# A two-pass graph product on one core: squares turned inside the ring, the last two blocks split 28 and 12 panels, and the last block's first sums added by VectorE

## The edit

The buffer `turned` is gone: each square is turned in its place in the ring, and the second product reads it there, in runs of 32 numbers that are two panels apart. A turn therefore waits until the first product has read the chunk (`a_used`), and a load waits until the second product has used the panels it overwrites (`t_used`). The first loads' order of products is kept but for one load. The last two blocks are cut into 28 and 12 panels. For the last block VectorE helps to copy y (`HURRIED`) and adds the sums of its first chunk to `h_sums` from PSUM itself (`add_first`), where ScalarE and GpSimd did so. The normalisation has five groups of 12, 8, 8, 8 and 4 panels, three of them ahead of the last products.

```diff
-    PA = NT // 2
-    CUT = [PA] * (NB - 2) + [PA + SUP] * 2
-    PW = (PA + SUP) // 2 * Q
+    CUT = [20] * (NB - 2) + [28] * 2
+    PW = max(CUT) // 2 * Q
     GA = 2
-    SLOT = GA * PA * Q
     SA = [w // (GA * Q) for w in WIDTH]
     FIRST = [2 * sum(SA[:b]) for b in range(NB + 1)]
     HALF = [0] + [b % 2 for b in range(NB - 1)]
     AT = [0, 3 * W // 8] + [0] * (NB - 2)
     COLUMN = [sum(WIDTH[:b]) for b in range(NB)]
-    R = 4
     LAST, PREV = NB - 1, NB - 2
-    FREE = FIRST[PREV] + SA[PREV]
     LATE = [(PREV, 8, 13), (LAST, 0, 8), (PREV, 13, 16), (LAST, 8, 16)]
-    NORM = [(0, 12), (12, 12), (24, 8), (32, 8)]
+    HURRIED = (0, 1, 2, LAST)
+    NORM = [(0, 12), (12, 8), (20, 8), (28, 8), (36, 4)]
+    EARLY = 3
...
-        turned = sb("turned", [P, R * SLOT])
...
-        sq_all = turned[:, 0:NT * D]
-        gz_all = turned[:, NT * D:2 * NT * D]
+        late_all = ring[:, HALF[PREV] * NT * W:]
+        sq_all = late_all[:, 0:NT * D]
+        gz_all = late_all[:, NT * D:2 * NT * D]
...
         def slot(b, k):
-            size = GA * chunk_of(b, k)[1] * Q
-            if b < PREV:
-                at = number(b, k) % R * SLOT
-            elif b == PREV and k == 3:
-                return ring[:, (HALF[LAST] * NT + NT - SUP) * W:][:, 0:size]
-            elif b == PREV and k < 8:
-                at = (0, 1, 2, 3, 0, 1, 2, 0)[k] * size
-            elif b == PREV:
-                at = (k - 8 if k < 13 else k - 11) * size
-                return first_panels(PREV)[:, at:at + size]
-            elif k < 4:
-                at = 5 * GA * (NT - CUT[PREV]) * Q + k * size
-                return first_panels(PREV)[:, at:at + size]
-            elif k < 7:
-                at = (k - 4) * size
-            elif k == 7:
-                return first_panels(PREV)[:, 0:size]
-            else:
-                at = (k - 8) * size
-                return first_panels(LAST)[:, at:at + size]
-            return turned[:, at:at + size]
-        def first_panels(b):
-            return ring[:, HALF[b] * NT * W:(HALF[b] * NT + CUT[b]) * W]
+            t, n = chunk_of(b, k)
+            at = GA * Q * (k % SA[b])
+            return panels(b)[:, t:t + n, at:at + GA * Q]
...
             def pace(b, s, h):
                 i = 2 * s + h
-                if i == 1:
-                    sp.wait_ge(t_used, FIRST[b - 2] + 7)
-                elif 2 <= i <= 6:
-                    sp.wait_ge(a_used, NS * (b - 5) + i + 4)
-                elif 7 <= i <= 9:
-                    sp.wait_ge(t_used, FIRST[b - 2] + 2 * i - 5)
-                elif i == 11:
-                    sp.wait_ge(t_used, FIRST[b - 2] + 15)
-                elif 12 <= i <= 16:
-                    sp.wait_ge(a_used, NS * (b - 4) + i - 11)
-                elif i >= 17:
-                    sp.wait_ge(t_used, FIRST[b - 1] + (4 if b == LAST and i == 18 else 2 * i - 33))
+                if i % 10 == 0:
+                    sp.wait_ge(t_used, FIRST[b - 2] + SA[b - 2] * (i // 10 + 1))
+                elif i <= 5:
+                    sp.wait_ge(a_used, NS * (b - 1) + i + 5)
+                elif i <= 9:
+                    sp.wait_ge(t_used, FIRST[b - 2] + SA[b - 2] + (2, 3, 5, 6)[i - 6])
+                elif i <= 15:
+                    sp.wait_ge(a_used, NS * b + i - 10)
+                else:
+                    sp.wait_ge(t_used, FIRST[b - 1] + (2, 3, 5, 6)[i - 16])
...
-                    if b == 3:
-                        sp.wait_ge(t_ready, FIRST[2])
-                    elif b > 3:
-                        sp.wait_ge(t_ready, FIRST[b - 2] + (SA[b - 2] if SUP * (s + 1) <= PA else 2 * SA[b - 2]))
+                    if b >= 3:
+                        sp.wait_ge(t_used, FIRST[b - 2] + (SA[b - 2] if SUP * s < CUT[b - 2] else 2 * SA[b - 2]))
...
-            for b in range(1, NB):
+            for b in range(1, LAST):
...
-            scale_z(1)
             scale_z(2)
+            scale_z(3)
...
-                    for dh in range(1 if b < 3 else 2):
+                    for dh in range(1 if b in HURRIED else 2):
...
             square_h(0)
             square_h(1)
+            square_h(2)
             root_h(0)
             root_h(1)
+            root_h(2)
+            square_z(1)
             square_z(0)
-            square_z(1)
+            square_z(2)
+            root_z(1)
             root_z(0)
-            root_z(1)
-            square_h(2)
             square_h(3)
-            root_h(2)
+            square_h(4)
+            root_z(2)
             root_h(3)
-            square_z(2)
+            root_h(4)
             square_z(3)
-            root_z(2)
+            square_z(4)
             root_z(3)
+            root_z(4)
...
             def turn(b, k):
-                n = number(b, k)
-                at = GA * Q * (k % SA[b])
-                t, panels_n = chunk_of(b, k)
-                if at == 0:
-                    for s in range(t // SUP, (t + panels_n) // SUP):
-                        landed(dve, b, s)
-                if b == LAST and k >= 8:
-                    dve.wait_ge(t_ready, FREE + 13)
-                elif b == PREV and k >= 13:
-                    dve.wait_ge(t_used, FREE + k - 10)
-                elif b == LAST and k == 7:
-                    dve.wait_ge(t_used, FREE + 2)
-                elif b == LAST and k >= 4:
-                    dve.wait_ge(t_used, FREE)
-                elif n >= FREE:
-                    dve.wait_ge(t_ready, FREE)
-                elif b == PREV and k == 3:
-                    dve.wait_ge(t_ready, FIRST[PREV])
-                elif b == PREV and 4 <= k < 7:
-                    dve.wait_ge(t_used, n - 3)
-                elif b == PREV:
-                    dve.wait_ge(t_used, n - 2)
-                elif n >= R:
-                    dve.wait_ge(t_used, n - R + 1)
-                of = panels(b)[:, t:t + panels_n, at:at + GA * Q]
-                nc.vector.transpose(slot(b, k).rearrange("p (m t i) -> p t m i", i=Q, m=GA),
-                                    of.rearrange("p t (m j) -> p t m j", j=Q)).then_inc(t_ready, 1)
+                if k % SA[b] == 0:
+                    dve.wait_ge(a_used, NS * b + sum(chunk_of(b, k)) // SUP)
+                squares = slot(b, k).rearrange("p t (m j) -> p t m j", j=Q)
+                nc.vector.transpose(squares, squares).then_inc(t_ready, 1)
...
+            def add_first():
+                dve.wait_ge(t_used, number(LAST, 7) + 1)
+                dve.wait_ge(h_added, moved(PREV, 0) + 4)
+                for g in range(4):
+                    to = sums_of(LAST, 0, g)
+                    nc.vector.tensor_tensor(to, sums_in(LAST, 0, g), to, ALU.add).then_inc(h_first, 1)
+            y_before = SA[:PREV] + [3] * 2
             for b in range(NB):
-                for k in range(2 * SA[b] if b < PREV else SA[b] if b == PREV else 0):
-                    if number(b, k) in y_after:
-                        turn_y(y_after[number(b, k)])
+                for k in range(2 * SA[b]):
+                    if k == y_before[b]:
+                        turn_y(b)
+                    if (b, k) == (LAST, 12):
+                        add_first()
                     turn(b, k)
-                    if (b, k) == (1, 3):
+                    if (b, k) == (0, 5):
...
+            invert(2)
+            scale_g(2)
+            add_c(2)
+            reduce_z(1)
             reduce_z(0)
-            reduce_z(1)
-            invert_z(0)
+            invert_z(1)
             dve.wait_ge(t_used, FIRST[NB])
-            dve.wait_ge(h_added, moved(PREV - 1, 1) + 4)
-            for k in range(2, 4):
+            for k in range(EARLY, len(NORM)):
                 t, n = NORM[k]
                 at = slice((t - CUT[LAST]) // 2, (t - CUT[LAST] + n) // 2)
                 for g in range(4):
                     last = nc.vector.tensor_tensor(to, sums_in(LAST, 1, g)[:, at], to, ALU.add)
                 last.then_inc(h_last, 1)
-            invert_z(1)
-            invert(2)
-            scale_g(2)
-            add_c(2)
+            reduce_z(2)
+            invert_z(0)
             invert(3)
             scale_g(3)
             add_c(3)
-            reduce_z(2)
+            invert_z(2)
+            invert(4)
+            scale_g(4)
+            add_c(4)
             reduce_z(3)
-            invert_z(2)
+            reduce_z(4)
             invert_z(3)
-            scale_z(3)
+            invert_z(4)
+            scale_z(4)
...
-                    if b >= 4 and t == SUP * s:
-                        mm.then_inc(a_used, 1)
-                if s == NS - 1:
-                    mm.then_inc(y_done, 1)
+                mm.then_inc(a_used, 1)
...
-                by_half = slot(b, k).rearrange("p (m t h i) -> p m h t i", m=GA, h=2, i=Q)
+                by_half = slot(b, k).rearrange("p (t h) (m i) -> p m h t i", h=2, i=Q)
...
-                    pe.wait_ge(h_added, moved(LAST, 0) + 4)
+                    pe.wait_ge(h_first, 4)
                 if k >= 2:
```

(109 more changed lines are left out.)

## The computation

```python
def ref(ego, adj, W_u, diag_u, par_u, W_i, diag_i, par_i, ln_gamma, ln_beta):   # ego 5120x64, adj 5120x5120, f32
    u = par_u[0] * par_u[1] * (diag_u[:, None] * ego_u @ W_u) + ego_u   # first 2048 rows
    i = par_i[0] * par_i[1] * (diag_i[:, None] * ego_i @ W_i) + ego_i   # other 3072 rows
    e = concatenate([u, i])
    h = adj @ (adj.T @ e)
    out = (h - mean(h)) * rsqrt(var(h) + 1e-5) * ln_gamma + ln_beta + ego
    return out
# result: layernorm(x + ref(x, ...)) over the 64 features, without gain or bias
```

## Where the time went without the edit

| | |
|---|---|
| time, median of 3 runs | 391.07 us (390.12 to 391.13) |
| the profiled execution | 390.56 us, span 388.8 us, granted TensorE clock 0.992 |
| TensorE busy (matmul) | 376.8 us, 97% |
| VectorE busy | 269.6 us, 69% |
| ScalarE, GpSimd busy | 104.1 us, 88.8 us |
| from HBM | 106.35 MB, mean 280 GB/s over the span |
| chain of waits that ended last | TensorE 86%, DMA and its issue 10%, VectorE 2% |

### Profiler output for the unedited kernel

One profiled execution on the slowest core, in us unless ns is written; L12 is line 12 of the kernel. 1 busy time (PEld: TensorE's weight loads), 2 busy tenths in 40 slices (PEclk: granted clock), 3 DMA queues, 4 the chain that ended last, 5 costly groups with the idle time before them and its releaser, 6 DMA issues.

```text
span 388.8 us, 15416 instructions
## 1 busy us (share of the span) xinstructions
PE 376.8 (97%) x7126; PEld 251.6 (65%) x7126; DVE 269.6 (69%) x276; ACT 104.1 (27%) x255; POOL 88.8 (23%) x100
## 2 busy tenths in 40 slices
PE   8989999999999999999999999999999999999991
PEld 7868766556666666666666666666666666566781
DVE  5997544665648494948557593948576584999976
ACT  2122210401250270143016102601520170025342
POOL 2300030303059311304030402213040304030432
PEclk9999999999999999999999999999999999999996
DMA  7999999999994989898898989898998999600004
GB/s 231 330 361 365 386 386 384 387 384 386 384 386 142 328 250 339 261 329 309 286 313 260 335 274 336 253 339 278 304 312 271 328 277 345 185 4 3 3 3 137
DMA packets 62582, 108.66 MB, mean 280 GB/s; under 512 B 3499, under 2 KB 16428, under 8 KB 62518
## 3 DMA queue, kind: packets, MB, share of 16 engines
q1 hardware_dynamic: 62208, 107.52, 81.8%
q10 hardware_dynamic: 310, 0.15, 0.2%
HBM read 106.35 MB, written 1.31 MB: 277 GB/s over the span
## 4 chain that ended last, share of the span: by engine, by line
PE 86%; SPq 7%; DMA 3%; DVE 2%; issue 0%; ACT 0%
PE psum L836 44%; PE psum L790 41%; SPq L354 6%; DMA ring<-in_adj_dram 3%; PE psum L854 1%; SPq L314 1%; PE psum L864 0%; DVE turned L691 0%; DVE x_all L697 0%; DVE x_all L710 0%; DVE h_sums L729 0%; SPq L301 0%; DVE y_rep L701 0%; ACT turned L509 0%; DVE y_rep L666 0%
## 5 line engine op out<-in xcount | busy, mean ns | idle before, releaser
L625 DVE STREAM_TRANSPOSE turned<-ring 128x1280 f32<-128x1280 f32 (+1 forms) x138 | 198.4, 1498 | 64.8 <-PE psum L836 64.1
L790 PE MATMUL psum<-ring,e_all 128*64 128x256 f32 (+2 forms) x1760 | 179.0, 361 | 1.0 <-DMA ring<-in_adj_dram 1.0
L790 PEld LDWEIGHTS psum<-ring,e_all 128*64 128x64 f32 x1760 | 118.9, 137 | 62.0 <-issue 11.4
L836 PE MATMUL psum<-turned,y_rep 32*64 32x320 f32 (+1 forms) x4416 | 157.9, 433 | 1.0 <-ACT y_rep L457 1.0
L836 PEld LDWEIGHTS psum<-turned,y_rep 32*64 32x64 f32 x4416 | 96.5, 132 | 57.7 <-issue 8.3
L402 POOL TENSOR_TENSOR h_sums<-h_new,h_sums 128x320 f32<-128x320 f32 (+1 forms) x72 | 61.4, 884 | 272.0 <-ACT h_new L470 272.0
L457 ACT COPY y_rep<-y_own 32x256 f32<-32x256 f32 (+2 forms) x152 | 59.5, 391 | 90.6 <-DVE y_own L635 88.8
L470 ACT COPY h_new<-psum 128x320 f32<-128x320 f32 (+1 forms) x72 | 29.3, 433 | 159.2 <-PE psum L836 139.9
L635 DVE STREAM_TRANSPOSE y_own<-psum 128x256 f32<-128x256 f32 (+2 forms) x11 | 4.6, 422 | 42.0 <-PE psum L790 42.0
L625 DVE STREAM_TRANSPOSE ring<-ring 128x1024 f32<-128x1024 f32 (+1 forms) x22 | 28.3, 1352 | 0.1
L836 PE MATMUL psum<-ring,y_rep 32*64 32x256 f32 (+1 forms) x704 | 22.5, 404 | 0.0
(11 more groups left out here) (57 smaller groups left out, 76.2 us busy)
## 6 DMA issues: line engine op xcount, KB each, us to landing
ring<-in_adj_dram SPq DMA_DIRECT2D x160, 512.0 KB, 5.4
ring<-in_adj_dram SPq DMA_DIRECT2D x10, 1024.0 KB, 14.2
ring<-in_adj_dram SPq DMA_DIRECT2D x10, 640.0 KB, 10.3
ring<-in_adj_dram SPq DMA_DIRECT2D x10, 384.0 KB, 7.2
x_all<-in_x_dram SPq DMA_DIRECT2D x5, 256.0 KB, 4.5
out_dram<-x_all SPq DMA_DIRECT2D x2, 384.0 KB, 3.3
out_dram<-x_all SPq DMA_DIRECT2D x2, 256.0 KB, 2.3
ring<-in_constants_dram ACTq DMA_DIRECT2D x1, 96.0 KB, 3.2
```

The source lines that it names most:

```text
L625: nc.vector.transpose(slot(b, k).rearrange("p (m t i) -> p t m i", i=Q, m=GA), of.rearrange("p t (m j) -> p t m j", j=Q)).then_inc(t_ready, 1)
L790: mm = pe.matmul(y_ps(b)[D * c:D * (c + 1), 0:cols], e_all[:, t * D:(t + 1) * D], panels(b)[:, t, cols * c:cols * (c + 1)], start=(t == 0) ...
L836: mm = pe.matmul(h_ps(b, chunk)[g][D * h:D * (h + 1), 0:cols], y_rep[b % 2][rows, m * D:(m + 1) * D], by_half[rows, i, h], start=(m == 0 a ...
```

## Forecast, written ahead of the run

TensorE was taken to bound the kernel, with nothing lost in the middle; at the end +0.9, +0.7, +0.7, +0.3 and -1.3 summed to +1.3 us. Predicted 392.4 us, range 389.8 to 395.3.

## On the chip

Change in run time: +0.79%.

| | before | after |
|---|---|---|
| time, median | 390.85 us (390.12 to 391.13, 5 runs) | 393.97 us (392.75 to 394.26, 5 runs) |
| ratio | | 1.0079, 95% interval 1.0059 to 1.0098 |
| the profiled execution | 390.56 us, span 388.8 us | 392.75 us, span 390.9 us |

The change made the kernel slower by 3.1 us. The profiled execution of after is its fastest and shows 2.2 of them; a second profiled execution of the same kernel, shown with the experiments, took 394.19 us.

A forecast was written before the change was run, and what follows sets the result against it.

The forecast's parts named there:

- TensorE sets the time, nearly without a wait: Whole kernel: TensorE busy for 376.8 of 388.8 us, nearly without a wait from 45 us to the tail; its work stays.
- Turning in place costs nothing in the middle, each wait keeps some 9 us of slack: Middle blocks: VectorE's and the loads' waits lengthen but keep some 9 us or more of slack, so nothing is expected.
- Strided squares cost no more: Middle blocks: reading the turned squares with strides was claimed to cost no different time.
- Narrow matmuls cost 0.9 us more, and a floor may make it worse: At the end: 512 matmuls go from 256 to 192 columns, estimated at 23 ns each, +0.9 us; a load-and-issue floor was suspected.
- Norm work of 28 panels for 24 ahead of the last product, +0.7 us: Ahead of the last product: norm groups hold 28 panels instead of 24, at 1.46 + 0.65 us per 12, so +0.7 us.
- A wait for the first sums, +0.7, and VectorE late by 0.3: At the end: four narrow slots may be too short for VectorE's turns and four large sums; +0.7 us, +0.3 at the last sums.
- The tail gets 1.3 us shorter: Behind the last product: the final group's 4 panels instead of 8 halve its work, but the group ahead occupies VectorE; -1.3 us.
- The sum: All terms, all at the end of the kernel, together +1.3 us.
- a floor of 28 ns under the narrow matmuls: At the end: if the 192-column matmuls cannot go below 28 ns each, the kernel takes 395 us.

## Looking back

### Why the prediction came out in its range, and which step missed

The main cause of the measured 3.1 us is the turning in place: alone, with the changed kernel's start, it took 2.3 us (1.3 to 3.2) more than the kernel before. A second kernel that turns in place and keeps the old cut, with VectorE's additional copies and sums, took 1.3 us (0.3 to 2.3) more. How it costs time is shown in part. A square turned in its place keeps its panels occupied until the second product has read it, so the next block's loads wait for that and arrive in a burst, and TensorE pauses behind them. With only such later loads for two blocks, put into the otherwise unaltered kernel before, the time rose by 1.1 us (0.3 to 1.8), and a pause of 1.7 us appeared near 123 us, at the same matmul as in the changed kernel; with the loads of one of these blocks spread out in the changed kernel, the pause shrank to 0.6 us. The smaller part of the 3.1 us is the cut of 28 and 12 panels with its five norm groups: the stretch from the first product of the last but one block to the end took 60.1 us before and 61.3 to 61.5 us after, and 60.1 us again with only the old cut and norm groups put back.

- **TensorE sets the time, nearly without a wait.** Right up to the last block. In the rates nothing changed: 4,096 matmuls of 320 columns took 144.5 us against 144.3. From 345.5 us on, VectorE became a second critical engine; it stands in the chain of waits up to the last sums, and both end together at 379.5 to 379.7 us. TensorE alone would still have set the end within 0.1 us there.
- **Turning in place costs nothing in the middle, each wait keeps some 9 us of slack.** This is the step that failed. It counted the slack between a load's landing and its use, and that was enough: TensorE had no wait for a load after 45 us in the profiles of the changed kernel. That the same loads, moved together, could slow TensorE was left out. From 116 to 123 us the data engines moved 390 GB/s in place of 209, and TensorE's 256 matmuls took 10.2 to 10.5 us in place of 8.8. Ahead of the last but one block, 1.0 us was lost in one profiled execution and 2.3 us in the other, where a further pause of 1.0 us came at 304 us. The middle was forecast as zero and held 1.7 to 1.9 us of the 3.1.
- **Strided squares cost no more.** Right, by the same 144.5 us.
- **Narrow matmuls cost 0.9 us more, and a floor may make it worse.** Wrong in size: a pair of one 192- and one 448-column matmul took 70.2 ns, one of 256 and one of 384 columns 71.3 ns. So down to 192 columns no floor above 22.3 ns showed for these pieces of 32 rows. The matmuls of two columns at 36 ns were a bad witness: they load weights of 128 rows, not of 32, and why they take longer was not tried. The Trainium skill, page "TensorE: Matmul & The Clock Gate", section "Back-to-back issue gap", gives an issue floor of about 25 ns for a single matmul of up to 64 columns. These pieces, of 192 columns and each with its own weight load, took 22.3 ns each, so that figure is no bound for them.
- **Norm work of 28 panels for 24 ahead of the last product, +0.7 us.** Right: the two groups of before took 4.1 us (367.9 to 372.0), the three of after 3.4 and 1.4 us.
- **A wait for the first sums, +0.7, and VectorE late by 0.3.** Measured 0.9 and 0.1 us. The reason was only half seen. VectorE was late not just for its large sums, but because it had to sit idle for 16.0 us until TensorE had used the seventh load of the last block, which the 28-panel chunk turned in place requires. With those loads used some 6 us earlier the wait fell to 0.34 us.
- **The tail gets 1.3 us shorter.** Measured 0.7 us: from the end of the last product to the end of the span 12.2 us before, 11.5 us after. Between the third group's additions and the fourth's, VectorE also reduces and inverts for the group ahead.
- **The sum.** The end was forecast as +1.3 us and measured +1.2 and +1.4 us in the two profiled executions. That agreement is luck in part: it has a narrow-slot term of 0.9 us that is not there and a tail term that was 0.6 us too large, and some 0.3 us of the measured sum belong to none of the terms.

The kernel took 394.0 us against the predicted 392.4, slower as forecast, with the larger half of the loss in a place that the prediction had declared empty. That it still lies inside the range of 389.8 to 395.3 us is luck: the upper end was drawn for a floor of 28 ns under the narrow matmuls, which did not show, and that width happened to cover the pauses.

What stays open: why turning in place alone costs 2.3 us and the later loads of two blocks alone 1.1. The two intervals overlap (1.3 to 3.2 and 0.3 to 1.8), and the further pauses (between 170 and 321 us, 0.3 to 4.3 us, in some executions and not in others) may hold the rest. The kernel before has such slow places too: 0.6 us near 77 us, 0.3 us near 190 us and 0.2 us near 280 us. A rival was not tested: turning in place also came with new waits for the loads of the later blocks, from block 5 on (`pace`), and no kernel had these alone. That a pause is TensorE waiting for its next instructions is inferred: from the wait's name ("issue"), from the fixed place after 172 matmuls, and from the instruction packet, which started at 119.8 us without a pause, at 120.5 us with 0.6 us of it, and at 121.2 us with 1.4 us. That the loads' timing brings the pause on is shown.

### What to carry to other kernels

Freeing a buffer by working in place moves the release of that memory from "copied" to "used", and with it every load behind it. Check not only whether the load still lands in time, but what the queue is doing when it catches up; a kernel with thousands of unrolled instructions shares the data engines with its own instruction fetch (here 56 packets of 16.4 KB). When a chunk is enlarged, look at which load its first step now waits for: the engine that must wait idles first and is critical afterwards.

### What the runs showed of the hardware

- TensorE paused for 1.4 to 1.7 us at the same instruction, at 123 to 126 us, in seven profiled executions of six kernels, when the data engines were full in the 7 us ahead of it, and for 0.6 us when they were 88% busy; with the engines at 55% there was none. Full engines did not do it by themselves: from 60 to 116 us they moved 385 to 386 GB/s in the kernel before, and the largest slow place there was of 0.6 us, near 77 us. The instruction queue moved 56 packets and 0.92 MB in the whole span, 16.4 KB each. The Trainium skill, page "Runtime: NRT & Kernel Launch", section "Instruction fetch mechanics", describes such a fetch in blocks of 16 KiB or 256 instructions, whose cost is mostly hidden; the packet size agrees with this trace, and the hiding fails here by those 1.4 to 1.7 us, if the inference above holds.
- Which pauses come later in the run differs from one execution to the next, and by more than the interval of small effects: one kernel's ten executions went from 392.7 to 397.8 us. A single profile can be 1.2 us better than its median, as that of the changed kernel was.
